# The prologue of an attention stage: transposed blocks in eight PSUM banks, evictions and placements on other engines, loads regrouped

**Profile.** One profiled execution on the slowest core, in us unless ns is written; L12 is line 12 of the kernel. 1 busy time (PEld: TensorE's weight loads), 2 busy tenths in 40 slices (PEclk: granted clock), 3 DMA queues, 4 the chain that ended last, 5 costly groups with the idle time before them and its releaser, 6 DMA issues. The chain is left out here.

```text
span 1318.8 us, 31499 instructions
## 1 busy us (share of the span) xinstructions
PE 1197.9 (91%) x8222; PEld 843.9 (64%) x8223; DVE 1038.3 (79%) x2816; ACT 698.9 (53%) x1453; POOL 595.0 (45%) x774
## 2 busy tenths in 40 slices
PE   3689999999999999999999697999999999999995
PEld 2377777777777777777777564555545555555553
DVE  4578888888888888888888437998977777777774
ACT  1767767677676776767677444333223333333332
POOL 2255555555555554554555100677413444334433
PEclk9899999999999999999999798999999999999997
DMA  6578686776867768677686643444843333333332
GB/s 174 163 242 288 237 290 233 258 268 244 291 223 278 253 246 292 235 277 248 246 288 234 225 127 104 129 116 137 202 81 54 55 55 56 56 56 55 55 55 28
DMA packets 105188, 235.88 MB, mean 179 GB/s; under 512 B 24536, under 2 KB 65248, under 8 KB 96704
## 3 DMA queue, kind: packets, MB, share of 16 engines
q1 hardware_dynamic: 89984, 211.23, 48.4%
q0 software_dynamic: 15168, 24.23, 9.4%
HBM read 124.43 MB, written 110.99 MB: 179 GB/s over the span
## 5 line engine op out<-in xcount | busy, mean ns | idle before, releaser
L411 ACT ACTIVATE S<-S,low 128x128 f32<-128x128 f32 (+3 forms) x515 | 289.5, 563 | 188.3 <-DVE low L534 176.1
L541 DVE COPY PT<-pT 128x512 f32<-128x512 f32 (+1 forms) x352 | 224.3, 637 | 70.5 <-PE pT L712 66.6
L1500 PE MATMUL ph<-W,xT 128*128 x568 | 268.9, 596 | 0.0
L534 DVE CUSTOM_DVE_ANT_0 S<-pK,R 128x128 f32<-128x128 f32 (+3 forms) x516 | 241.9, 478 | 4.6 <-issue 2.7
L704 PE MATMUL pK<-kz,qz 128*128 128x128 f32 (+3 forms) x516 | 199.1, 391 | 23.7 <-DVE low L534 23.0
L712 PE MATMUL pT<-ident,S 128*128 128x128 f32 x1280 | 203.8, 279 | 8.7 <-ACT S L411 5.5
L1056 POOL DMA_INDIRECT out_dram<-y_both,add_idx x71 | 119.1, 1678 | 201.4 <-DMA out_dram<-y_both,add_idx 185.6
L405 ACT ACTIVATE E<-pE 128x512 f32<-128x512 f32 (+1 forms) x364 | 199.1, 548 | 5.2 <-PE pE L698 3.4
L1222 DVE TENSOR_TENSOR u<-ph,B 128x512 f32<-128x512 f32 x206 | 139.7, 687 | 58.7 <-PE ph L1500 49.4
L712 PEld LDWEIGHTS pT<-ident,S 128*128 128x128 f32 x1280 | 146.6, 141 | 37.5 <-issue 21.4
L357 POOL TENSOR_SCALAR_AFFINE_SELECT R<-R 128x512 f32<-128x512 f32 x130 | 82.4, 634 | 169.5 <-DMA R<-rel 155.4
(11 more groups left out here) (174 smaller groups left out, 1884.7 us busy)
## 6 DMA issues: line engine op xcount, KB each, us to landing
rel<-E SPq DMA_DIRECT2D x33, 1024.0 KB, 4.8
R<-rel SPq DMA_DIRECT2D x33, 1024.0 KB, 5.6
rel<-E SPq DMA_DIRECT2D x33, 768.0 KB, 4.0
R<-rel SPq DMA_DIRECT2D x33, 768.0 KB, 6.6
rel<-E SPq DMA_DIRECT2D x33, 512.0 KB, 2.9
R<-rel SPq DMA_DIRECT2D x33, 512.0 KB, 4.8
scratch<-in_L_ffn_w_dram SPq DMA_DIRECT2D x40, 256.0 KB, 2.9
xrow<-slot_rows SPq DMA_DIRECT2D x71, 128.0 KB, 2.0
```

The source lines that it names most:

```text
L411: nc.scalar.activation(s, s, ACT.Exp, bias=low[i][:, h:h + 1], scale=-1.0).then_inc(expd, 1)
L534: nc.vector.tensor_tensor_reduce(out=S[i][:, h, :], in0=pK[h % 2][:, 0:WIDTH[i]], in1=R[i][:, h, :], scale=-SCALE, scalar=-MASKED, op0=ALU ...
L541: nc.vector.tensor_copy(PT[n % 2][:, h:h + len(hs), 0:i + 1, :], place(n, h)[:, 0:len(hs) * (i + 1), :].rearrange("p (h j) q -> p h j q", ...
L1500: return nc.tensor.matmul(ph[k][:], rows, W13[:, e, c, at:at + F2], start=(c == 0), stop=(c == KD - 1))
```

**Timings so far.**

- median of 3 runs: 1324.28 us (1323.54 to 1325.64)
- profiled execution: 1320.53 us, span 1318.8 us
- busy, share of the span: PE 91%, DVE 79%, ACT 53%, POOL 45%
- granted TensorE clock, 8 to 36 us / 56 to 64 / 64 to 72 / 72 to 180: 1.00 / 0.65 / 0.50 / 1.00
- PE busy, 8 to 13 us / 13 to 20 / 20 to 28: 1.09 / 3.35 / 4.46 us
- four transposes into one bank: 1.09 to 1.12 us
- a projection (4 matmuls) at 28.70 and 33.90 us / at 49.13 and 52.37 us: 3.78 each / 1.88 and 1.98 us
- placement in qz, one of eight: ACT 0.63 us, POOL 0.61 us
- qhi and xq, the two evictions of a query: 0.69 and 0.68 us; split on DVE 0.75 us
- X rest, 3.5 MB, issued at 20.33 us: lands 15.3 us later

**Computes.**

```python
q = (einsum('bsd,ed->bse', layernorm(x), Wq) + bq)   # (8, 512, 256), 16 heads of 16
k = (einsum('bsd,ed->bse', ctx, Wk) + bk)
v = (einsum('bsd,ed->bse', ctx, Wv) + bv)
QEr  = einsum('bhsd,ld->bhsl', q, Er)                # relative positions, Er is (512, 16)
Srel = skew(QEr)                                     # pad by one column, reshape, drop a row
attn = softmax(where(causal, (q @ k.T + Srel) / sqrt(16), -inf))
x = x + tanh(g_xattn) * (attn @ v)
x = x + tanh(g_ffn) * moe(layernorm(x))              # 8 experts, top 2, one shared expert
```

**Modification.** The nine transposed blocks (with the two biases as a new one, b) go to banks of their own, eight in all (wv takes that of er), with a semaphore for all and one for each eviction. ScalarE evicts wq, b and xnT, VectorE er, wk, ctxT and wv; a weight is doubled by a broadcast read and no longer by two copies. The placements of the first queries are spread over ScalarE (3) and VectorE (5), those of the second are GpSimd's. Fills of V and PT move from VectorE to GpSimd. Er is loaded once and spread to eight copies by GpSimd, the biases are loaded in four DMAs as rows and transposed, and the weights have one semaphore each. The projection q1 stands ahead of the relative products of units 2 and 3, and the values behind them. The loop is not changed.

```diff
             for n, w in enumerate((t.Wq, t.Wk, t.Wv)):
-                sp.dma_start(w_in[:, n], w.rearrange("(k p) d -> p k d", p=P)).then_inc(w_loaded, 16)
+                if n == 1:
+                    sp.dma_start(er_rows[:, :, 0, :], t.Er.rearrange("(t p) d -> p t d", p=P)).then_inc(er_loaded, 16)
+                    sp.dma_start(low_rows[:], t.c_low_rows).then_inc(c_load, 16)
+                    for w2, src in enumerate((t.bq, t.bk)):
+                        for g in range(2):
+                            sp.dma_start(b_rows[:, w2, :, g, :], src.rearrange("(c h d) -> c h d", c=STAGES, h=HS)).then_inc(b_loaded, 16)
+                sp.dma_start(w_in[:, n], w.rearrange("(k p) d -> p k d", p=P)).then_inc(w_loaded[n], 16)
             sp.dma_start(ctx_first, t.ctx_dram[0].rearrange("(t p) d -> p t d", p=P)).then_inc(ctx_loaded, 16)
-            for r in range(P // DH):
-                sp.dma_start(er_in[:, :, r, :], t.Er.rearrange("(t p) d -> p t d", p=P)).then_inc(er_loaded, 16)
...
-            for n, (dst, src) in enumerate(((bq, t.bq), (bk, t.bk))):
-                v = src.rearrange("(c h d) -> h d c", c=STAGES, h=HS)
-                for h in range(HS):
-                    for g in range(2):
-                        r = ROWS * h + DH * g
-                        sp.dma_start(dst[r:r + DH, :], v[h], allow_slow_non_contiguous=True).then_inc(b_loaded, 16)
...
-        PRE_TASKS = ["wq", "wk", "wv", "xnT0", "xnT1", "ctxT0", "ctxT1", "er", "q0", "k", "v", "q1", "q2"]
+        PRE_TASKS = ["q0", "k", "q1", "q2"]
+        PRE_BANK = [pM, pO, pM, pO]
+        TURNED = ["wq", "b", "wk", "er", "xnT0", "xnT1", "ctxT0", "ctxT1", "wv"]
...
# GpSimd
-            for q in sum(qz, []):
+            for q in qz[0] + qz[1]:
                 nc.gpsimd.memset(q[:].bitcast(F32), 0.0).then_inc(q_zero, 1)
-            pool.wait_ge(q_zero, STAGES * HS)
+            pool.wait_ge(er_loaded, 16)
+            nc.gpsimd.tensor_copy(er_in, er_rows.broadcast_to([P, TB, P // DH, DH])).then_inc(er_spread, 1)
+            for q in qz[2] + qz[3]:
+                nc.gpsimd.memset(q[:].bitcast(F32), 0.0).then_inc(q_zero, 1)
+            for v in V:
+                nc.gpsimd.memset(v[:], 1.0).then_inc(ones_in, 1)
+            pool.wait_ge(ones_in, 2)
+            nc.gpsimd.memset(V[1][:, :, :, 0:DH], 0.0).then_inc(t_out, 1)
+            for pt in PT:
+                nc.gpsimd.memset(pt[:], 1.0).then_inc(t_out, 1)
             split_k(0, 0, PRE_NUMBER["k"])
             pool.wait_ge(k_split, 2)
             mask(0, 1)
+            pool.wait_ge(q_low, 2)
+            for h in range(HS):
+                place_q(1, h, 1)
+            pool.wait_ge(q_other, 2 * HS)
             mask(1, 1)
...
# ScalarE
-            evict("xnT0", 0, PRE_NUMBER["xnT0"])
-            evict("xnT1", 0, PRE_NUMBER["xnT1"])
+            act.wait_ge(turned_mm, TURNED.index("wq") + 1)
...
+            act.wait_ge(b_out, 1)
+            evict("q", 0, PRE_NUMBER["q0"])
+            act.wait_ge(q_zero, STAGES * HS)
+            act.wait_ge(q_low, 1)
+            for h in range(HS - 1):
+                place_other(h)
+            evict("xk", 0, PRE_NUMBER["k"], pO)
+            first_e(range(2))
+            evict("q", 1, PRE_NUMBER["q1"])
+            first_e(range(2, TB))
             act.wait_ge(c_load, 48)
             nc.scalar.activation(tanh_g[:], tanh_g[:], ACT.Tanh).then_inc(g_done, 1)
-            act.wait_ge(b_loaded, 16 * B_DMAS)
-            evict("q", 0, PRE_NUMBER["q0"])
-            act.wait_ge(q_zero, STAGES * HS)
-            place_both(0)
-            evict("xk", 0, PRE_NUMBER["k"])
-            first_e(range(TB))
-            evict("q", 1, PRE_NUMBER["q1"])
+            act.wait_ge(q_low, 2)
+            evict("q", 2, PRE_NUMBER["q2"], pO)
+            first_e(range(TB, LEAD))
             act.wait_ge(ln_var, 3)
             nc.scalar.activation(rstd[:, TB:], var[:, TB:], ACT.Sqrt).then_inc(ln_root, 1)
-            place_both(1)
-            evict("q", 2, PRE_NUMBER["q2"])
-            first_e(range(TB, LEAD))
...
# VectorE
-            evict("v", 0, PRE_NUMBER["v"])
+            dve.wait_ge(bv_loaded, 16)
+            dve.wait_ge(ones_in, 2)
+            dve.wait_ge(v_mm, 1)
+            values_to(0, v_out)
+            split_q(1, PRE_NUMBER["q1"])
             moments(rest)
-            split_q(1, PRE_NUMBER["q1"])
             split_q(2, PRE_NUMBER["q2"])
...
# TensorE
             pe.wait_ge(ident_in, 16)
-            pe.wait_ge(w_loaded, 16 * 3)
-            for n, w in enumerate(PRE_TASKS):
-                if w == "v":
-                    first_relative(range(2))
-                if w == "q1":
-                    first_relative(range(2, TB))
-                ahead(n, w)
+            for w in TURNED[:-1]:
+                turn_first(w)
+            pe.wait_ge(wq_out, KD)
+            pe.wait_ge(b_out, 1)
+            pe.wait_ge(xn_out, KD)
+            ahead("q0")
+            pe.wait_ge(wk_out, KD)
+            pe.wait_ge(ctx_out, KD)
+            ahead("k")
+            turn_first("wv")
+            first_relative(range(2))
+            ahead("q1")
+            first_relative(range(2, TB))
+            pe.wait_ge(wv_out, 1)
+            pe.wait_ge(misc_out, PRE_NUMBER["q1"])
+            values(0, range(TB)).then_inc(v_mm, 1)
+            ahead("q2")
             first_relative(range(TB, LEAD))
```

More of the change, by code:

```diff
@@ L88, in attention @@
         er_in = t.scratch[:, n_w:n_w + TB * P].rearrange("p (t r d) -> p t r d", t=TB, d=DH)
+        at_b = n_w + TB * P + TB * DH
+        b_rows = t.scratch[0:STAGES, at_b:at_b + 2 * P].rearrange("p (w h g d) -> p w h g d", w=2, h=HS, g=2)
+        er_rows = t.scratch[:, n_w + TB * P:n_w + TB * P + TB * DH].rearrange("p (t r d) -> p t r d", t=TB, r=1)
         wqT = sb("wqT", [P, KD, STAGES, HS, 2, DH])
@@ L91, in attention @@
         wvT = sb("wvT", [P, KD, D])
-        bq = sb("bias_q", [P, STAGES])
-        bk = sb("bias_k", [P, STAGES])
+        b_qk = sb("bias_qk", [P, 2 * STAGES])
+        bq, bk = b_qk[:, 0:STAGES], b_qk[:, STAGES:]
         bv = sb("bias_v", [P, D])
@@ L136, in attention @@
         ident_in = sem("ident_in")
-        w_loaded = sem("w_loaded")
+        w_loaded = [sem(f"w_loaded{i}") for i in range(3)]
+        er_spread = sem("er_spread")
+        turned_mm = sem("turned_mm")
+        b_out, wq_out, wk_out, wv_out, er_out = (sem(n) for n in ("b_out", "wq_out", "wk_out", "wv_out", "er_out"))
+        xn_out, ctx_out = sem("first_xn_out"), sem("first_ctx_out")
+        v_mm, v_out = sem("first_v_mm"), sem("first_v_out")
         er_loaded = sem("er_loaded")
@@ L179, in attention @@
         c_load = sem("c_load")
-        B_DMAS = 2 * 2 * HS + 1
-        PRE = 3 + 1 + 9
+        B_DMAS = 4
+        bv_loaded = sem("bv_loaded")
+        PRE = 4
         PER = 14
@@ L245, in ended @@
             return UNITS * b + n + 2
-        PRE_TASKS = ["wq", "wk", "wv", "xnT0", "xnT1", "ctxT0", "ctxT1", "er", "q0", "k", "v", "q1", "q2"]
+        PRE_TASKS = ["q0", "k", "q1", "q2"]
+        PRE_BANK = [pM, pO, pM, pO]
+        TURNED = ["wq", "b", "wk", "er", "xnT0", "xnT1", "ctxT0", "ctxT1", "wv"]
+        TURNED_BANK = dict(wq=pE[0], b=pM, wk=pE[1], er=pK[0], xnT0=pO, xnT1=pK[1], ctxT0=pT[0][:].rearrange("p t q -> p (t q)"), ctxT1=pT[1][:].rearrange("p t q -> p (t q)"), wv=pK[0])
         PRE_NUMBER = {w: n + 1 for n, w in enumerate(PRE_TASKS)}
@@ L268, in _ @@
             for n, w in enumerate((t.Wq, t.Wk, t.Wv)):
-                sp.dma_start(w_in[:, n], w.rearrange("(k p) d -> p k d", p=P)).then_inc(w_loaded, 16)
+                if n == 1:
[5 more added lines that the diff above has]
+                sp.dma_start(w_in[:, n], w.rearrange("(k p) d -> p k d", p=P)).then_inc(w_loaded[n], 16)
             sp.dma_start(ctx_first, t.ctx_dram[0].rearrange("(t p) d -> p t d", p=P)).then_inc(ctx_loaded, 16)
-            for r in range(P // DH):
-                sp.dma_start(er_in[:, :, r, :], t.Er.rearrange("(t p) d -> p t d", p=P)).then_inc(er_loaded, 16)
-            sp.dma_start(low_rows[:], t.c_low_rows).then_inc(c_load, 16)
             sp.dma_start(tanh_g[:, 0:1], t.g_xattn.rearrange("(a n) -> a n", a=1).broadcast_to([P, 1])).then_inc(c_load, 16)
             sp.dma_start(tanh_g[:, 1:2], t.g_ffn.rearrange("(a n) -> a n", a=1).broadcast_to([P, 1])).then_inc(c_load, 16)
-            for n, (dst, src) in enumerate(((bq, t.bq), (bk, t.bk))):
-                v = src.rearrange("(c h d) -> h d c", c=STAGES, h=HS)
-                for h in range(HS):
-                    for g in range(2):
-                        r = ROWS * h + DH * g
-                        sp.dma_start(dst[r:r + DH, :], v[h], allow_slow_non_contiguous=True).then_inc(b_loaded, 16)
-            sp.dma_start(bv[:], t.bv.rearrange("(a n) -> a n", a=1).broadcast_to([P, D])).then_inc(b_loaded, 16)
+            sp.dma_start(bv[:], t.bv.rearrange("(a n) -> a n", a=1).broadcast_to([P, D])).then_inc(bv_loaded, 16)
```

(116 more changed lines are left out.)

**Forecast.** The prediction took waits between engines, not throughput, to bind the first 64 us. First relative products 15 us earlier, part given back, left 12.5 us at the loop: 1324.3 - 12.5 = 1312 us, 1305.5 to 1317.5 in 8 of 10.

**Effect.** Faster: a run takes 1.3% less time than it did.

The changed kernel takes 1307.48 us (median of 4 runs, 1304.44 to 1310.72), the kernel before 1323.91 us (4 runs, 1323.47 to 1325.64): a ratio of 0.9872 with a 95% interval of 0.9845 to 0.99, or 16.4 us less, between 13 and 20.5. The profiled execution took 1304.44 us, span 1302.7. The four runs lie in two pairs, near 1304.6 and near 1310.4 us; the profile is of the faster pair, and why there are two is not known.

What follows compares the result with a forecast made beforehand.

Steps and rivals of the forecast that it cites:

- two terms of the sum: Before the loop: first relative products 15 us earlier, then time given back, leaving 12.5 us at the loop's first product.
- Hand-offs, not throughput, bind the prologue: First 64 us: TensorE works 1.09 us out of 5 between 8 and 13 us, its transposed blocks awaiting evictions in one bank.
- First relative products 15 us earlier: Prologue: projection from about 16 to 20 us, then evictions, split and placements, products at about 25 us instead of 40.16.
- The projection was taken at the slow rate: First query projection on TensorE, before the first relative products: 3.78 us, ending at about 20 us.
- priced at 3 us: Placements of the first queries, shared between engines ahead of the first relative products: 3 us.
- xn was to be ready at 10.3 us: Start of the prologue: X lands at 5.8 us, VectorE starts the moments there and not at 8.28, xn ready at 10.3.
- The values and the placement on GpSimd give back 2.5 us: Late prologue: second split waits behind values until near 40 us, GpSimd places in about 6 us, unit-4 products at about 47.
- the opening of the door: Loads at the start: X lands at 5.8 us, so TensorE starts on Wq at about 6.
- The loop's first product: Entry into the loop: first product at about 51.5 us and not at 63.87, 12.5 us earlier.
- The chain of stores and loads of rel doesn't bind: Prologue's stores and loads of rel: start with the first products, move by 13 to 14 us, and don't bind.
- What is saved at the entry passes through: The loop over the batches goes by semaphores between engines, so an earlier entry, 12.5 us, should pass through whole.
- The way to no gain: Loop entry: colliding loads and slower GpSimd placement, entry no earlier, 0.50 clock for longer, 1328 us; chance of slower 0.02.

**Why the prediction was right, and where it was off.**

The forecast was a gain of 12.5 us, to 1312 us, within 1305.5 to 1317.5. Measured: 1323.91 us before, 1307.48 after, 16.4 us less (95% interval 13 to 20.5). The direction and the range held, the size was low: two terms of the sum were off, both to the same side.

**The main cause.** The first 64 us of the kernel were a serial chain, and two changes shorten it together: the transposes no longer share a bank, and the 3.5 MB load of the rest of X starts at 9.3 us and not at 20.3. With the eight transposes through one bank again, all else as changed, the kernel took 1316.46 us: 9.0 of the 16.4 us are lost. With the loads of before, all else as changed, it took 1316.39: 8.9 are lost; with only the 3.5 MB load held back to 20 us, 1313.76. The kernel before with nothing but the banks took 1318.20, 5.3 us less than its 1323.54 in that session. So the two parts lean on each other: the banks bring the first relative products forward (from 40.16 to 31.94 us alone), but then VectorE idles 9.28 us for X, which lands at 35.8 us as before, and a part of the gain is given back. What the spreading of evictions and placements over the engines adds is open: with the first queries placed by ScalarE alone the loop's first transposes came 3.55 us later, but the time, 1307.52 us in one run, doesn't tell.

**Hand-offs, not throughput, bind the prologue: right.** The prediction read TensorE's 1.09 us of work in 5 as waiting for evictions (of nine transposed blocks, it said; the kernel before has eight). Without the shared bank TensorE was busy 6.98 of 7 us between 13 and 20 us, and the first query projection started at 15.69 us, where about 16 was forecast and 28.70 was before. With the eight transposes through one bank it started at 22.34.

**First relative products 15 us earlier: right in kind, 2.5 us too small.** They came at 22.62 us, 17.5 us earlier. The projection was taken at the slow rate, 3.78 us, but took 2.21: its matmuls mostly ran at 0.47 us each and not at 0.94, right behind 16 transposes without a gap. That is 1.6 us; another 0.5 are in the placements, priced at 3 us and done in 2.5 from the end of the split (20.15) to the products, and 0.3 in the start. One step on the way was wrong and cost nothing: xn was to be ready at 10.3 us, but VectorE's four normalisations took 2.67 us for 1.38 before, and it was ready at 11.9, about when TensorE got to it.

**The values and the placement on GpSimd give back 2.5 us: the step that failed.** The forecast put the split of the second queries near 40 us and the relative products of unit 4, the last of the prologue, near 47. They came at 34.96 and 41.99, with 6.0 us of placements between, as priced: only 0.5 of the 17.5 us had been given back, and 0.7 at the loop's first transposes of the scores (51.97 us for 68.79, 16.8 earlier). The values were done on TensorE by 34.2 us, and VectorE had the rest of X at 27.8 us, 8 us earlier than before, so that its moments no longer held the split. With the 3.5 MB load at 20 us the split came at 38.33, nearer to the forecast. The prediction had the loads only as the opening of the door (X at 5.8 us, Wq at 6); that the rest of X moves by 11 us stood in no term of its sum. The gain forecast, 12.5 us, with the 2.5 us of the first products and the 1.8 that were not given back is 16.8, what the transposes show.

**The loop's first product, 49.16 us for 51.5 forecast: partly luck.** The products of unit 4 came 5.0 us earlier than forecast, the loop's first product only 2.3: in between TensorE waited 3.14 us for "issue", for nothing that the profile shows, where it waited 0.41 before. The prediction had no such wait, and it hid about half of the error. In the kernel before the like wait fell on ScalarE (5.15 us) and held the transposes, so it is no loss against before.

**"The chain of stores and loads of rel doesn't bind": not refuted, and slower than forecast.** From first to fifth store the chain took 23.4 us in the changed kernel (23.91 to 47.33) against 20.5 before (41.45 to 61.91), as its first store now shares the queue with the rest of X, and its first load follows after 4.6 us and not 2.0. Its stores come 17.5 to 14.6 us earlier, where 13 to 14 was forecast. It doesn't set the entry: ahead of the loop's first product no engine but GpSimd waits for more of it than the store and the load of unit 0, and GpSimd not for more than the load of unit 1; with the 3.5 MB load at 20 us ScalarE and GpSimd begin the loop at 53.25 and 53.16 us, before the fifth store at 54.12, and with the transposes through one bank TensorE begins it 7.8 us after that store. Whether its transfers lengthen the wait for "issue" is not shown. The chain can bind behind the entry: with the 3.5 MB load at 20 us it took 30.0 us, the first R load 9.3 us behind its store, and TensorE later stood 2.48 us for GpSimd, which had waited for R. The Trainium skill, "DMA: Bandwidth & Descriptors", section "Queues, rings and completion order", says that a DMA engine takes descriptors of one ring in order; the 9.3 us of a 256 KB store behind 3.5 MB agree with it.

**What comes next in line.** With the split of the second queries moved ahead of VectorE's other work the unit-4 products came another 5.1 us earlier, the loop's first transposes only 1.3: TensorE now waited 4.78 us for VectorE, which was busy with the moments of X. The time, 1304.23 us, has a ratio to before of 0.9873 against 0.9872, with intervals too wide for 1.3 us.

**What is saved at the entry passes through: right within what can be told.** 16.8 us at the loop's first transposes, 17.6 at the last load of ctx and 16.1 in the span of the profiled executions. A batch of the loop took 83.03 us before and 82.83 after (581.2 and 579.8 us over seven), and with the second split early 83.06, so that its 1.3 us were lost again; nothing tried here tells what sets this 0.3%.

**The slow clock at the entry.** The way to no gain was that the loop would enter no earlier and run at the granted clock 0.50 for longer. The granted clock stood at 0.50 for 13.6 us around the entry before (58.4 to 72.0 us) and for 13.6 us after (40.2 to 53.9): the stretch moved with the entry and was not longer.

**What to carry to other kernels.**

In a prologue, look for tasks that share one buffer and alternate between two engines: free banks cost nothing there, and the gain is the evictions that no longer stand between the tasks. Then ask which wait ends last next, a large load that is needed later or a serial chain through HBM: without the earlier load the banks gave 5 us and not 16, and with TensorE's last products of the prologue another 5 us earlier the loop came only 1.3 us earlier, as VectorE was next. A large load belongs on the queue early, both for those who wait for its data and for the small stores behind it: a store of 256 KB took 9.3 us behind 3.5 MB and 2.0 on a free queue. And read a wait's releaser against the kernel: a wait that the profile put down to a store was, by the kernel, for one that had landed 15 us before the wait ended.

**What the runs showed of the hardware.**

- TensorE's rate at the start is not what the granted clock says. Between 28 and 36 us of the kernel before the profile shows a granted clock of 1.00, yet two projections take 3.78 us each, 0.94 us for one matmul of 512 columns; the same projection takes 1.88 us at 17.74 us of the changed kernel, when TensorE had been busy since 11.95 us with hardly a gap between groups. Half the rate is 1.2 of 2.4 GHz. In the changed kernel the projection at 24.5 us, soon after a pause of 2.56 us, took 2.90 us. The Trainium skill, "TensorE: Matmul & The Clock Gate", section "What's actually happening", says that the throttled clock is the default and activity releases it; the durations agree with that, the granted clock of 1.00 in the profile does not.
- The wait for "issue" at the loop's entry was 3.14 us on TensorE in the changed kernel, 5.82 with the transposes through one bank and 5.09 with the 3.5 MB load late, and 0.41 in the kernel before, where ScalarE waited 5.15 us instead. In each trace packets of the DMA queues that the profile names "instruction" move shortly before the wait ends: at 45 to 47 us (TensorE goes on at 49.16), 57 to 60 (61.16), 51 to 54 (54.51) and 66 to 68 (ScalarE at 68.25). That fits a loading of the loop's code, but no run isolated it.
- VectorE's four normalisations of 128x256 took 2.67 us in the changed kernel, while GpSimd was filling tiles, and 1.38 in the kernel before, with GpSimd idle; its third split of 128x512 took 1.21 us there, while GpSimd was masking R, and 0.75 us with the second split moved ahead, when GpSimd stood idle. The cause was not isolated.
- A 32x512 placement took 0.44 us on VectorE (1.77 us for four), 0.64 on ScalarE (1.93 for three) and 0.61 on GpSimd.
